# The mask of the turned attention scores: written into PSUM by a ScalarE copy, in place of a matmul

## The edit

ScalarE copies the mask block of tile t+2 into the bank just after the exponential of tile t has read it. The score matmul of tile t+2 adds onto what lies there (`start=False`), and the mask matmul is left out. Two matmuls at the start of the stage write both banks once before the first copies.

```diff
+            def seed(g, t):
+
+                wait(act, exp_done, g, t - 2)
+                act.copy(ps[:, T + t % 2], f(mask_t[:, t % C])).then_inc(seeded.sem, 1)
+
...
             def start():
-                credit(act, exp_done, xt_hi, qk_hi, v_done, row_done)
+                credit(act, exp_done, seeded, xt_hi, qk_hi, v_done, row_done)
                 act.copy(ident_r[:], ident[:]).then_inc(identity, 1)
+                act.wait_ge(primed, 1)
+                seed(0, 0)
+                seed(0, 1)
                 turned_x(0, 0)
...
             def slot(g, t, inside):
                 if inside(t):
                     exponent(g, t)
+                if inside(t + 2):
+                    seed(g, t + 2)
                 if t % C == 2 and inside(t // C + 1, C):
                     row(g, t // C + 1)
...
-                wait(pe, exp_done, g, t - 2)
+                wait(pe, seeded, g, t)
                 j, h = m // HEADS % BODY, m % HEADS
                 pe.matmul(ps[:, T + t % 2], stack[:, j, h, 1, c * P:(c + 1) * P], stack[:, j, h, 0],
-                          start=True, stop=False)
-                pe.matmul(ps[:, T + t % 2], ident_r[:], mask_t[:, c], start=False, stop=True).then_inc(t_ready.sem, 1)
+                          start=False, stop=True, skip_group_check=True).then_inc(t_ready.sem, 1)
...
                 pe.wait_ge(identity, 1)
+                for bank in range(T, T + 2):
+                    last = pe.matmul(ps[:, bank], ident_r[:], mask_t[:, 0], start=True, stop=True)
+                last.then_inc(primed, 1)
                 pe.wait_ge(filled, 1)
```

More of the change, by code:

```diff
@@ L1542, in self_attention @@
         stacked = [count(f"stacked{m}", 16 * 3) for m in range(BHD)]
-        s_ready, masked_done, t_ready, exp_done = (count(n, BT) for n in ("s_ready", "masked_done", "t_ready", "exp_done"))
+        s_ready, masked_done, seeded, t_ready, exp_done = (count(n, BT) for n in (
+            "s_ready", "masked_done", "seeded", "t_ready", "exp_done"))
         low_hi, low_lo, row_ready, row_done, o_ready, rec_done, o_done = (count(n, BHD) for n in (
             "low_hi", "low_lo", "row_ready", "row_done", "o_ready", "rec_done", "o_done"))
-        filled, identity, stored = sem("t_filled"), sem("t_identity"), sem("t_stored")
+        filled, identity, primed, stored = sem("t_filled"), sem("t_identity"), sem("t_primed"), sem("t_stored")
         BODIES = BATCH // BODY
```

## The program it belongs to

```python
qkv = h @ W                                     # h: (16, 512, 128), 4 heads of 32
mask = jnp.where(adj == 0, -jnp.inf, 0.0)       # (512, 512), the same for all graphs and heads
scores = jnp.einsum('bhid,bhjd->bhij', q, k) / np.sqrt(HEAD_DIM) + mask
attn = jax.nn.softmax(scores, axis=-1)
out = jnp.einsum('bhij,bhjd->bhid', attn, v)
x = _layernorm(x + out)
```

## Where the time went without the edit

| what | value |
|---|---|
| median time of three runs | 1640.51 us (1640.17 to 1640.64) |
| time of the profiled execution: its span | 1639.4 us |
| TensorE (PE) busy | 1477.5 us, 90% |
| VectorE (DVE) busy | 896.3 us, 55% |
| ScalarE (ACT) busy | 576.9 us, 35% |
| chain that ended last, largest share | PE 30%, DVE 1% |
| L1805 mask matmul, x256 | 101.7 us, 397 ns each |
| L1803 turned score matmul, x256 | 117.3 us, 458 ns each |
| L1786 unturned score matmul, x256 | 103.3 us, 406 ns each |
| L1641 exponential, x256 | 153.1 us, 598 ns each; idle 187.1 us before it, 186.9 us of it until PE L1805 |

### Profiler output for the unedited kernel

One profiled execution on the slowest core, in us unless ns is written; L12 is line 12 of the kernel. 1 busy time (PEld: TensorE's weight loads), 2 busy tenths in 40 slices (PEclk: granted clock), 3 DMA queues, 4 the chain that ended last, 5 costly groups with the idle time before them and its releaser, 6 DMA issues. The chain is left out here.

```text
span 1639.4 us, 25733 instructions
## 1 busy us (share of the span) xinstructions
PE 1477.5 (90%) x8096; PEld 1257.9 (77%) x8096; DVE 896.3 (55%) x2586; ACT 576.9 (35%) x1079; POOL 282.2 (17%) x333
## 2 busy tenths in 40 slices
PE   5899999995999899989999919674999999999997
PEld 4688988884768767957966818573799999999997
DVE  6623343434545655665574573594556556556553
ACT  2211202111444354344444404321444444444443
POOL 0054334213100200020010033152011111121001
PEclk9999999997899999999999959875899999999998
DMA  6010000002000000000000020001322222222210
GB/s 165 0 33 20 13 13 26 0 0 83 1 1 1 1 0 0 0 0 0 0 0 1 1 98 1 1 0 39 78 58 66 58 64 61 64 54 66 61 43 14
DMA packets 39354, 48.45 MB, mean 30 GB/s; under 512 B 5495, under 2 KB 23421, under 8 KB 39037
## 3 DMA queue, kind: packets, MB, share of 16 engines
q1 hardware_dynamic: 39292, 47.69, 11.6%
HBM read 18.31 MB, written 4.19 MB: 14 GB/s over the span
## 5 line engine op out<-in xcount | busy, mean ns | idle before, releaser
L1816 PEld LDWEIGHTS t_banks<-t_v,t_prob 128*128 128x128 f32 x2048 | 269.5, 192 | 22.0
L1702 DVE CUSTOM_DVE_ANT_0 t_masked<-t_banks,t_mask 128x512 f32<-128x512 f32 x256 | 176.2, 690 | 136.0 <-PE t_banks L1786 136.0
L1816 PE MATMUL t_banks<-t_v,t_prob 128*128 128x33 f32 x2048 | 250.5, 267 | 0.0
L1641 ACT ACTIVATE t_prob<-t_banks 128x512 f32<-128x512 f32 x256 | 153.1, 598 | 187.1 <-PE t_banks L1805 186.9
L880 ACT ACTIVATE d_gates<-d_banks,d_gate_bias 128x256 f32<-128x256 f32 (+2 forms) x312 | 163.1, 567 | 109.7 <-PE d_banks L98 106.1
L96 PE MATMUL d_banks<-d_h_split,d_wih_split 128*128 128x256 f32 (+2 forms) x312 | 149.5, 479 | 14.4 <-DVE d_h_split L720 10.6
L98 PE MATMUL d_banks<-d_h_split,d_wih_split 128*128 128x256 f32 (+2 forms) x312 | 148.9, 477 | 0.0
L97 PE MATMUL d_banks<-d_h_split,d_wih_split 128*128 128x256 f32 (+2 forms) x312 | 148.8, 477 | 0.0
L1803 PE MATMUL t_banks<-t_stack 98*128 98x512 f32 x256 | 117.3, 458 | 0.4 <-ACT t_stack L1668 0.4
L134 POOL TENSOR_SCALAR ln_var_eps<-ln_mean_var 128x4 f32<-128x4 f32 x48 | 13.0, 271 | 587.2 <-DVE ln_mean_var L126 587.2
L1786 PE MATMUL t_banks<-t_stack 96*128 96x512 f32 x256 | 103.3, 406 | 0.0
(11 more groups left out here) (347 smaller groups left out, 3302.9 us busy)
## 6 DMA issues: line engine op xcount, KB each, us to landing
t_stack<-t_qk SPq DMA_DIRECT2D x192, 128.0 KB, 2.4
x_all<-in_x SPq DMA_DIRECT2D x16, 256.0 KB, 5.4
xt<-in_xT SPq DMA_DIRECT2D x16, 256.0 KB, 2.6
out<-x_all SPq DMA_DIRECT2D x16, 256.0 KB, 2.3
s_adjt<-in_adjT SPq DMA_DIRECT2D x1, 1024.0 KB, 5.5
s_adj<-in_adj SPq DMA_DIRECT2D x1, 1024.0 KB, 7.8
d_at<-in_adjT SPq DMA_DIRECT2D x1, 1024.0 KB, 5.3
d_wih<-in_WihT SPq DMA_DIRECT2D x1, 1024.0 KB, 5.1
```

Source lines behind the costliest of these rows:

```text
L1641: act.activation(prob[:, m % 4, c], ps[:, T + t % 2], ACT.Exp, scale=-1.0).then_inc(exp_done.sem, 1)
L1702: dve.tensor_tensor_reduce(masked[:, t % 2], ps[:, S + t % 2], mask[:, c], 1.0, -BIG, ALU.add, ALU.min, low[:, m % 4, c:c + 1]).then_inc(m ...
L1816: last = pe.matmul(ps[:, O + m % 2, q * (DH + 1):(q + 1) * (DH + 1)], prob[:, m % 4, c, q * P:(q + 1) * P], v_w[:, j, c, h], start=c == 0, ...
```

## Expected

The prediction took TensorE to bound the kernel where the change acts. From 1640.5 us it took 60 us for the mask matmuls and added 2 us for collisions: 1582.5 us, range 1577 to 1602 us.

## Measured

Change in run time: +18.3%.

| | before | after |
|---|---|---|
| median | 1640.58 us (1640.17 to 1640.83, 4 runs) | 1941.33 us (1939.69 to 1943.65, 4 runs) |
| ratio | | 1.1833, 95% interval 1.1816 to 1.1849 |
| profiled execution's span | 1639.4 us | 1941.9 us |
| mean granted TensorE clock | 0.940 | 0.749 |
| turned score matmuls, first to last start | 1157.9 to 1623.2 us | 1161.0 to 1922.0 us |

What follows compares the result with a forecast made beforehand.

Steps and rivals of the forecast that it cites:

- TensorE bounds the stage and ScalarE has room: Last stage, 1400 to 1500 us: TensorE busy 100.0 of 100 us, ScalarE 46.2; with copies ScalarE 79 against TensorE's 87.
- the mask matmul takes 0.24 us of the engine in a slot: Each of 256 slots: removing the mask matmul saves 0.24 us, 60 us in all; plain slot 1.60 to about 1.36 us.
- the copy fits behind the exponential: Per slot on ScalarE: copy starts 0.62 us after an exponential, lasts 0.57; one bank's round 1.8 us against 2.7 us.
- The allowance of 2 us for collisions: Last stage: 2 us added for slots with other copies, the last eight slots, the priming and first two copies.
- 1640.5 - 60 + 2: Whole kernel: time before, less 60 us for the mask matmuls, plus 2 us for collisions, giving 1582.5 us.
- The way to slower: Last stage: small copy waits lower TensorE's clock to 0.81, remaining 405 us take 500, kernel 1675 us; slower's chance 0.04.
- The chance of 0.04 for slower: Whole kernel: probability given to a slower result, beside 0.94 for faster and 0.02 for within 0.2%.

## Afterwards

### Why the prediction was wrong

**The main cause.** The mask matmul did more than add the mask: it was one of three wide matmuls (512 columns) in a slot, beside eight records of narrow ones (33 columns). Without it TensorE's granted clock stays at 0.50 in the whole last stage, where it was 1.00. With the mask matmul left out and no ScalarE copy at all, the kernel took the same 1941.6 us; with a useless 512-column matmul put in its place, copies included, the clock was 1.00 again and the kernel took 1644.3 us. What is lost: the measured +301 us is the -60 us that the mask matmul's time is worth at the full clock, and some +361 us for the low clock. The traces bear out both sizes. Sixteen slots, with all that belongs to one graph, took 29.97 us before the change (1409.88 to 1439.85 us), 26.27 us without the mask matmul at the full clock (1226.80 to 1253.07 us, in the changed kernel with a wide matmul repeated at the start and in the first 32 slots, which lifted the clock), and 49.28 us in the changed kernel (1424.94 to 1474.22 us). Over 16 graphs that is 59 us saved and, as an estimate, 368 us lost.

**That TensorE bounds the stage and ScalarE has room** was right. TensorE is busy for 100.00 of 100 us after the change too. ScalarE was forecast at 79 us of work for the slots that took 100 us before. With the copies in place and a third wide matmul in each slot, so that the slots took what they took before, it measured 78.2 us.

**That the mask matmul takes 0.24 us of the engine in a slot** was right at the full clock. Where the changed kernel's slot ran at it, for 60 us after the repeated wide matmuls had lifted the clock, it took 1.36 us, as forecast. TensorE had no gap there either: 20.00 of 20 us busy from 1240 to 1260 us, with ScalarE at 17.50.

**That the copy fits behind the exponential** was right: it starts 0.63 us after the exponential and lasts 0.59 us. The allowance of 2 us for collisions hid nothing of weight: with the copies and a third wide matmul the kernel was 0.03% to 0.32% slower than before, which is 0.5 to 5.2 us.

**The step that failed** is the sum, "1640.5 - 60 + 2". It carried the full clock of the kernel before over to a different mix of work, and took 256 x 0.24 us off as if the other instructions would keep their times. They didn't: the wide matmul's record went from 0.40 to 0.63 us and the eight narrow records' hold on the engine from 0.81 to 1.56 us.

The end of the kernel before had a sign of it, which the prediction didn't use. Its last wide matmul starts at 1623.55 us, and after it TensorE has narrow output matmuls alone:

```profile
1624.00:1626.00 2.00, 2.00 (x20) 2.00 (x19) 0.28 (x2) 0.58 (x1) 0.00 (x0) 1.00 0.00 0
1626.00:1628.00 2.00, 2.00 (x19) 2.00 (x19) 0.20 (x1) 0.00 (x0) 0.00 (x0) 0.97 0.00 0
1628.00:1630.00 2.00, 2.00 (x11) 2.00 (x11) 0.00 (x0) 0.00 (x0) 0.00 (x0) 0.50 0.00 0
```

The clock goes from 1.00 to 0.50 with TensorE busy for 2.00 of 2 us: in this kernel a full engine was already no guarantee of the full clock.

**The way to slower**, which the prediction put at 1675 us, had the right quantity, a lower granted clock, but the wrong trigger and size. It asked for idle gaps made by waits for the copies, and took 0.81 from a stretch with idle time. There were no gaps in the stage's steady part, and the clock was 0.50, which cost some 361 us and not 95. The chance of 0.04 for slower allowed for no way in which an always busy TensorE loses its full clock. The Trainium skill's page "TensorE: Matmul & The Clock Gate", in its section on the HAM clock gate, says that the throttled state is the default and that activity releases it, with the gate set by how busy the engine has been. That the clock is released by activity agrees with the trace of the kernel before: 0.50 at 7.21 of 10 us busy from 1150 to 1160 us, 1.00 at 5.00 of 5 us busy from 1165 us on. As a rule on busy time, it would keep the clock at 1.00 here, and the trace differs: 0.50 at 100.00 busy of 100 us, for over 700 us. The measurement decides: the busy time of the profile does not tell which level is granted.

**What stays open.** Which property of the wide matmuls counts isn't separated: the narrow ones differ in columns per weight load and in type (the output products are plain fp32, the scores fp32r). Why the lifted clock held for about 60 us of the changed kernel's slots and then fell, with TensorE never idle, was not tried. Four of the six experiments are single runs; what they show is read from their granted clock (1.00 or 0.50) and from differences of 26 us and more, or, without the mask matmul and without a copy, from a time within 0.3 us of the changed kernel's. And no kernel here keeps the 60 us: a wide matmul in each slot costs them, and one in every second slot doesn't lift the clock.

### What to carry to other kernels

Where TensorE is the bottleneck, a matmul taken out changes the mix of what is left, and here the mix decided the granted clock: before forecasting "minus its time", see which of the slot's matmuls are wide and which are narrow, with a weight load for few columns, look in the trace before for a stretch in which the engine is full and the clock is down, and give the case in which the clock stays at 0.50 a real chance. Taking narrow matmuls out instead may be safer, but that was not tried with all three wide ones in place; with two wide ones and half of the narrow ones the clock swung, and the kernel took 1667.8 us, more than before the change. When a change to TensorE's work gives a result of the wrong sign, read the PEclk line before the waits: a busy share of 100% with fewer records per 100 us is a slow clock, and a run with a dummy wide matmul tests it.

### What the runs showed of the hardware that was not expected

- TensorE at 100.00 busy of 100 us stayed at the granted clock 0.50 for over 700 us, with two 512-column matmuls and eight records of 33 columns in a slot; with a third wide one it was 1.00.
- The clock has a memory here: slots with two wide matmuls held 1.00 for 60 us (1214 to 1275 us) after 32 slots with three, and in the changed kernel, where none came before them, the clock never rose from 0.50.
- After those 60 us it fell while TensorE was fully busy, not in a gap, and so it did at the end of the kernel before, with narrow matmuls alone (0.97, then 0.50, at 2.00 of 2 us busy). With half of the narrow matmuls left out it swung between the two levels (window means 0.76, 0.58, 0.68) until about 1580 us.
- From 1.00 to 0.50 the distances between starts grew by 1.8 to 1.9 times, and not by 2: from a wide matmul to what follows it 0.24 to 0.43 us, over the eight narrow records 0.81 to 1.56 us, over the plain slot 1.36 to 2.56 us.
- A ScalarE copy of 128x512 from SBUF into PSUM took 590 ns, about what the copy from PSUM to SBUF of that size took (587 ns).
